# An attention and FFN layer on one core: the inputs of the opening in one packed array, and 72 warming products in place of 40

### What does this kernel compute?

```python
def reference(x, Wq, Wk, Wv, Wo, w_router, wq, ..., ln2_w):          # x: (2, 1024, 512) float32
    # layer 1: 16 heads of 128, a token sees the blocks of 64 tokens at most 2 blocks away
    q, k, v = split_heads(x @ Wq), split_heads(x @ Wk), split_heads(x @ Wv)   # W: (512, 2048)
    attn = softmax(q @ k.T / sqrt(128) + block_mask)
    x = layernorm(x + merge_heads(attn @ v) @ Wo)
    # layer 2: of each sequence the 128 tokens with the highest x @ w_router go through
    # rms-norm, causal attention with rope, and a gated FFN; the others pass unchanged
    x = layernorm(x + sparse_block(x, w_router, wq, ..., ln2_w))
    return x
```

### Which lines change?

`kernel()` builds one array, `opening`, that holds the four pieces of the first sequence and the two halves each of the first q and k weights, piece after piece, each as 128 lines in the order in which SBUF takes it: lines of 4 KB for a piece of x (2 KB before) and of 2 KB for a half of a weight (four runs of 512 bytes before). The raw halves of the weights now lie one behind the other in SBUF, and the splits read them there. Order and sizes of the loads stay. `WARM[0]` goes from 40 to 72.

```diff
-WARM = (40, 0, 0, 44, 20)
+WARM = (72, 0, 0, 44, 20)
...
+OPENING = (("x", 0), ("q", 0), ("k", 0), ("x", 1), ("x", 2), ("x", 3), ("q", 1), ("k", 1))
...
+        def raw_half(n, half):
+            return wraw[n][:, half * D:(half + 1) * D].rearrange("p (k n) -> p k n", k=KT)
+
+        def opening_piece(*name):
+            at, width = 0, 0
+            for piece in OPENING:
+                at, width = at + P * width, 2 * D if piece[0] == "x" else D
+                if piece == name:
+                    return opening[at:at + P * width].rearrange("(p n) -> p n", p=P)
...
-                    hi_part(of_half(wsp[slot_of[n]][0], half), of_half(wraw[n][:], half), "wfirst", n, half)
+                    hi_part(of_half(wsp[slot_of[n]][0], half), raw_half(n, half), "wfirst", n, half)
...
-                    lo_part(lo, of_half(wraw[n][:], half), hi, "wfirst", n, half)
+                    lo_part(lo, raw_half(n, half), hi, "wfirst", n, half)
...
-                    src = xt[b, k * P:(k + 2) * P, c * CH:(c + 1) * CH].rearrange("(k p) n -> p k n", p=P)
                     if b == 0:
-                        e.dma_start(yacc[:, 2 * p:2 * p + 2, :], src).then_inc(x_first_loaded[p].sem, 16)
+                        e.dma_start(yacc[:, 2 * p:2 * p + 2, :].rearrange("p k n -> p (k n)"), opening_piece("x", p)
+                                    ).then_inc(x_first_loaded[p].sem, 16)
                     else:
+                        src = xt[k * P:(k + 2) * P, c * CH:(c + 1) * CH].rearrange("(k p) n -> p k n", p=P)
...
-                    src = stream[n][1][:, :, half * HD:(half + 1) * HD]
-                    e.dma_start(of_half(wraw[n][:], half), src).then_inc(first_loaded[2 * n + half].sem, 16)
+                    e.dma_start(wraw[n][:, half * D:(half + 1) * D], opening_piece("qk"[n], half)
+                                ).then_inc(first_loaded[2 * n + half].sem, 16)
...
+    turned = np.swapaxes(inputs["L0_attn_hidden_states"], 1, 2)
+    arrays["xt"] = np.ascontiguousarray(turned[1])
+    pieces = []
+    for which, p in OPENING:
+        if which == "x":
+            k, c = 2 * (p % 2), p // 2
+            a = turned[0, k * P:(k + 2) * P, c * CH:(c + 1) * CH]
+        else:
+            a = np.asarray(inputs[f"L0_attn_W{which}"])[:, p * HD:(p + 1) * HD]
+        pieces.append(np.swapaxes(a.reshape(-1, P, a.shape[1]), 0, 1).reshape(-1))
+    arrays["opening"] = np.concatenate(pieces)
```

More of the change, by code:

```diff
@@ L594, with build @@
 TURN = {what: n for n, what in enumerate(IN_TURN)}
-def build(nc, x, xt, Wq, Wk, Wv, Wo, w_router, wq, wk, wv, wo, w_gate, w_up, w_down, ln1_w, ln2_w, bqkv, rope, out):
+def build(nc, x, xt, opening, Wq, Wk, Wv, Wo, w_router, wq, wk, wv, wo, w_gate, w_up, w_down, ln1_w, ln2_w, bqkv, rope, out):
     with ExitStack() as ctx:
@@ L2588 @@
         args.append(nc.dram_tensor(f"in_{name}", a.shape, mybir.dt.from_np(a.dtype), kind="ExternalInput").ap())
-    arrays["xt"] = np.ascontiguousarray(np.swapaxes(inputs["L0_attn_hidden_states"], 1, 2))
-    args.insert(1, nc.dram_tensor("xt", arrays["xt"].shape, F32, kind="ExternalInput").ap())
+    turned = np.swapaxes(inputs["L0_attn_hidden_states"], 1, 2)
[9 more added lines that the diff above has]
+    arrays["opening"] = np.concatenate(pieces)
+    for at, name in enumerate(("xt", "opening")):
+        args.insert(1 + at, nc.dram_tensor(name, arrays[name].shape, F32, kind="ExternalInput").ap())
     arrays["bqkv"] = np.concatenate([inputs[f"L0_ffn_b{which}"] for which in "qkv"])
```

### What did one profiled run look like?

One profiled execution on the slowest core, in us unless ns is written; L12 is line 12 of the kernel. 1 busy time (PEld: TensorE's weight loads), 2 busy tenths in 40 slices (PEclk: granted clock), 3 DMA queues, 4 the chain that ended last, 5 costly groups with the idle time before them and its releaser, 6 DMA issues.

```text
span 1211.4 us, 19371 instructions
## 1 busy us (share of the span) xinstructions
PE 1180.1 (97%) x6686; PEld 1029.3 (85%) x6686; DVE 903.3 (75%) x2483; ACT 623.0 (51%) x1449; POOL 517.9 (43%) x468
## 2 busy tenths in 40 slices
PE   8999999999999999999999999999999999999997
PEld 7988888898889898887888888889888985578986
DVE  5767767777777668987798978777777689978633
ACT  5644545454445445555555445444544554559663
POOL 3534444453444433566544445443444446200155
PEclk9999999999999999999999999999999999999999
DMA  7443434343434245364643343424335369536662
GB/s 245 99 106 87 80 74 94 78 90 75 81 71 100 65 78 118 83 157 103 165 103 83 89 94 73 110 55 101 66 83 112 82 122 300 201 127 190 193 218 96
DMA packets 252913, 137.62 MB, mean 114 GB/s; under 512 B 191680, under 2 KB 225472, under 8 KB 252816
## 3 DMA queue, kind: packets, MB, share of 16 engines
q1 hardware_dynamic: 246640, 124.59, 43.3%
q10 hardware_dynamic: 5760, 10.49, 2.6%
q0 software_dynamic: 416, 1.31, 0.3%
HBM read 81.30 MB, written 8.91 MB: 74 GB/s over the span
## 4 chain that ended last, share of the span: by engine, by line
PE 76%; DMA 8%; DVE 7%; POOL 4%; ACT 3%; issue 1%; ACTq 0%; POOLq 0%; DVEq 0%; SPq 0%
PE proj L1526 40%; PE y L1526 13%; PE o L1526 10%; PE s L1526 7%; DMA turned<-prob 5%; PE tp L1526 3%; PE s L1534 2%; ACT arena L1812 2%; DVE arena L2046 2%; POOL arena L2398 1%; PE o L1534 1%; POOL arena L2408 1%; DVE prob L2094 1%; DVE prob L2096 1%; PE proj L1534 1%
## 5 line engine op out<-in xcount | busy, mean ns | idle before, releaser
L1526 PE MATMUL proj<-arena 128*128 128x512 f32 (+1 forms) x3492 | 637.8, 334 | 9.6 <-DVE arena L2046 6.8
L1526 PEld LDWEIGHTS proj<-arena 128*128 128x128 f32 x3492 | 533.8, 190 | 75.9 <-DVE arena L2046 11.6
L2408 POOL TENSOR_SCALAR arena<-turned 128x384 fp32r<-128x384 f16 (+1 forms) x256 | 279.3, 1097 | 459.9 <-DMA turned<-prob 394.0
L1812 ACT ACTIVATE arena<-proj 128x512 fp32r<-128x512 f32 (+1 forms) x251 | 121.7, 487 | 212.3 <-PE proj L1526 184.7
L2398 POOL TENSOR_TENSOR arena<-wraw,arena 128x1024 fp32r<-128x1024 f32 x73 | 175.5, 2408 | 92.2 <-ACT arena L1812 92.0
L1526 PE MATMUL y<-arena 128*128 128x512 f32 x816 | 210.1, 393 | 1.9 <-POOL arena L2398 0.9
L2046 DVE TENSOR_TENSOR arena<-proj,arena 128x512 fp32r<-128x512 f32 (+1 forms) x251 | 136.6, 550 | 91.4 <-ACT arena L1812 90.3
L1526 PE MATMUL o<-arena 128*128 128x256 f32 (+3 forms) x978 | 169.3, 305 | 6.9 <-POOL arena L2408 6.1
L1869 ACT ACTIVATE arena<-turned 128x384 fp32r<-128x384 f16 (+1 forms) x256 | 123.5, 494 | 102.3 <-DMA turned<-prob 99.0
L1526 PEld LDWEIGHTS y<-arena 128*128 128x128 f32 x816 | 149.5, 189 | 31.0 <-DVE yacc L2131 1.8
L1526 PEld LDWEIGHTS o<-arena 128*128 128x128 f32 x978 | 149.3, 190 | 18.2 <-issue 5.5
(11 more groups left out here) (162 smaller groups left out, 972.1 us busy)
## 6 DMA issues: line engine op xcount, KB each, us to landing
wraw<-in_L_attn_Wv SPq DMA_DIRECT2D x16, 512.0 KB, 3.9
wraw<-in_L_attn_Wo SPq DMA_DIRECT2D x16, 512.0 KB, 4.1
wraw<-in_L_attn_Wq SPq DMA_DIRECT2D x15, 512.0 KB, 4.1
wraw<-in_L_attn_Wk SPq DMA_DIRECT2D x15, 512.0 KB, 4.2
turned<-prob SPq DMA_TRANSPOSE x256, 2.8
y_dram<-yacc ACTq DMA_DIRECT2D x16, 256.0 KB, 4.2
out<-works ACTq DMA_DIRECT2D x16, 256.0 KB, 4.2
wraw<-in_L_ffn_wq SPq DMA_DIRECT2D x8, 512.0 KB, 4.6
```

What stands on the lines that cost most here:

```text
L1526: ins = e.matmul(out_ap, l[a], r[b], start=first and i == 0 and j == 0, stop=final and i == n - 1 and j == 2, skip_group_check=skip)
L1812: e.activation(dst, src, ACT.Copy).then_inc(*S_.inc(*name, "hi"))
L2408: e.tensor_scalar(strided(pT[1], js[0] * 3 * P + (i - js[0] + 1) * P, 2 * P, n, P), tT[i % 2][:, n:2 * n, :], 1.0 / PROB_SCALE, None, ALU. ...
```

### How long did it take before?

| what | us |
|---|---|
| median of 3 runs | 1209.76 |
| lowest and highest run | 1205.08, 1210.97 |
| the profiled execution's own time | 1213.56 |
| its span in the profile | 1211.4 |
| TensorE products, busy | 1180.1 (97%) |
| VectorE, busy | 903.3 (75%) |
| ScalarE, busy | 623.0 (51%) |
| share of TensorE in the chain that ended last | 76% |
| share of DMA in that chain | 8% |

### Did it help?

New time over old: 0.9936, so faster.

| | before | after |
|---|---|---|
| median, us | 1208.88 (9 runs) | 1201.47 (9 runs) |
| lowest to highest, us | 1205.08 to 1213.21 | 1199.36 to 1204.11 |
| ratio after / before | | 0.9936, 95% interval 0.9922 to 0.9950 |
| the profiled execution's own time, us | 1213.56 | 1201.00 |
| its span, us | 1211.4 | 1198.8 |

The kernel became faster by 6 to 9.4 us; the forecast was 1206.5 us with a lower bound of 1201.5, which the new median just passes. The profiled execution of before was a long one, so the two spans lie 12.6 us apart where the medians lie 7.4 us apart.

The account below looks back on a forecast made before the run. The prediction took TensorE to bound the opening from its first product on; 2.8 us gained there, most lasting to the end, against 1209.76 us was given as 1206.5 us, range 1201.5 to 1211.0 us.

Parts of the forecast that it names:

- TensorE ran below its rate in the opening: The 24 q and k products of head 0 ran at a lower clock level; at full rate 5.5 us, not 8.62.
- the warming ends near 8.5 us and sets the start: Clock rises during the 72 warming products, which end near 8.5 us; splits are done by then, so warming sets the start.
- the forecast of 1 us: In the opening, longer lines bring x and the weight halves in sooner, perhaps by 1 us.
- these 2.8 us: Opening gain: head 0's 24 products end near 14.0 instead of 16.8 us; 1.7 us if warming lasts to 9.6 us.
- the time moves by the opening alone: After the opening, the chain stays with TensorE and most of the 2.8 us lasts to the end; little else intervenes.
- The way to a slower kernel that was named: Clock stays low during the 72: products start at 9.6 us, take 8.62 us, kernel ends at 1211.2 us; no separate chance.

### Why was the prediction wrong?

The main cause of the measured 7.4 us is not the opening. It is that the change puts 32 more products, each with its load of weights, into TensorE's stream of instructions, and so moves the points at which that stream is loaded; later waits for transposes become shorter, and the clock falls less often behind them. The runs show it from both sides. With the opening of the changed kernel kept, by 40 warming products of double width, the kernel took 1210.1 us and had a ratio to before of 1.0003: nothing was left of the gain. With a start of the real products as late as 12.1 us, 72 warming products of double width took 1205.0 us (ratio 0.9976) and 141 of the old width took 1209.3 us (1.0017).

That TensorE ran below its rate in the opening: right. The 24 products of head 0, predicted at 5.5 us, took 5.83 us in place of 8.62, and the clock rose during the warming. The Trainium skill, page "TensorE: Matmul & The Clock Gate", section "Part 1: The HAM clock gate (the "warmup" mystery)", says that the default state is throttled and that activity releases the throttle; the trace agrees, with 12 warming products per us early and 22 per us later.

That the warming ends near 8.5 us and sets the start: a small miss. It ended near 7.4 us, and the first real product started at 7.29 us. The first split of x started at 4.60 us in place of 5.49, so that load came 0.9 us sooner, as the forecast of 1 us had it. Head 0 was done by 12.96 us, not 14.0: 3.7 us gained in this pair of profiles, not 2.8.

That these 2.8 us are what a typical run gains in the opening: too much for the kernel before, which was read from one profile. A second profile of it took 7.16 us for the 24 products in place of 8.62, and a run with packing alone took 5.77. When the clock rises with 40 warming products differs from one execution to the next; with 72 it was up at the first product in all three profiles that had 72 of the old width (5.74, 5.83 and 6.07 us). So the 3.7 us of the first pair owe part of their size to a slow profile of before.

That the time moves by the opening alone: this is the step that failed. The prediction said that there is little else which a start 3 us earlier would meet, and put the rest of the kernel at nothing. That the 32 added products also move the rest of TensorE's instruction stream did not enter it, and this term is the larger one: the runs put it at 4 to 7 us, against 1 to 2 us for the opening. (The prediction's 2.8 us taken from 1209.76 us give 1207.0, not 1206.5 us, so the forecast was 0.5 us lower than its own sum.)

The size of that term is an estimate, 4 to 7 of the 7.4 us, and comes out in three ways. Between the kernel with 40 warming products of double width and the changed one the ratios differ by 0.0060 to 0.0067, or 7.2 to 8.1 us, of which 0.7 to 1.0 us is the later start: 6 to 7 us. Between 168 and 200 products, which are 40 and 72 with 128 more and so about one block more, the ratios differ by 0.0024 or 2.9 us, the medians by 1.9 us, in favour of 200, although that starts 2.15 us later: 4 to 5 us. By its parts: the mean granted clock is 0.9957 with 40 and 0.9984 with 72, and 0.0027 of 1208 us is 3.3 us; the idle time of TensorE from 20 to 1190 us is 18.27 us in the mean of five profiles with 40 or 168 products (15.6 to 19.5) and 15.95 us in five with 72 or 200 (15.0 to 17.2), 2.3 us less. Together 5.6 us.

What is left of the 7.4 us for the opening, 1 to 2 us, is a remainder and not a measurement: the two kernels that start the real products early with 40 warming products show no gain (1.0002 and 1.0003, each to about 0.0017 or 2 us). What the packed lines add to the warming is open too: packing alone measured 1.0002 (0.9985 to 1.0019), and warming alone 0.9959 (0.9945 to 0.9972) against 0.9936 (0.9922 to 0.9950) and 0.9943 (0.9925 to 0.9962) with both, and these intervals overlap.

How the number of products acts can be followed at one place. A block of 16 KB is loaded about every 127 products, so 32 products more shift every block by a quarter of a block against the work: in the five profiles with 40 or 168 products one is loaded when 171 products behind the warming have started, and in the five with 72 or 200 when 142 or 143 have. Near 65 us the kernels with 40 and 168 products have a block beside a transpose of probabilities, and TensorE waits 1.8 to 2.2 us for it; those with 72 and 200 have none within 6 us, and it waits 0.7 to 1.0 us. That 168 goes with 40 and 200 with 72 says that the place counts and not the number.

That the block holds up the transpose is shown by the landings. TensorE waits there, through GpSimd, for the first of two transposes that are issued one after the other. In the five profiles with 72 or 200 products the first lands 4.9 to 5.2 us after its issue and the second 4.1 to 4.5 us. In four profiles with 40 or 168, the block comes while both are in flight, and they take 6.2 to 6.5 and 5.5 to 5.8 us: 1.3 us more, about as much as TensorE waits longer. In the second profile of the kernel before, the block came 2.7 us ahead of the first one's issue; the transpose that was in flight then took 3.8 us in place of 2.8, and the two behind it were late as well (6.2 and 5.2 us). With 141 products, the block came 0.2 us before the first one landed: that one took 4.8 us, the second 5.6 us, and TensorE waited 0.57 us. So what counts here is which transfers are still to land when the block comes.

Near 546 us the wait is 2.1 to 3.0 us in five of the six profiles with 40, 141 or 168 products, 0.8 us in the sixth, and nothing in the five with 72 or 200, which have a wait of 0.6 to 1.0 us at 526 to 534 us instead; that chain was not followed, and neither was the sum over all blocks. How a block delays a transfer, by sharing the DMA engines for one, stays inferred.

The Trainium skill, page "Runtime: NRT & Kernel Launch", section "Instruction fetch mechanics", says that each engine's instructions come in blocks of 16 KiB or 256 instructions over a DMA queue of its own, and that the cost of crossing to the next is mostly hidden. The first agrees with 53 blocks for 6,718 products of two instructions each. The second does not hold for the whole kernel here, where the place of the blocks goes with an estimated 4 to 7 us, through other transfers. The Trainium skill, page "DMA: Bandwidth & Descriptors", section "Queues, rings and completion order", says that a DMA engine serves its queues in turn, a packet at a time; no run here shows which DMA engine a block was on.

The way to a slower kernel that was named, a clock that does not rise during the 72 products, did not come. A late start does cost what it delays: the products behind head 0 started 7.6 to 7.9 us later with 200 products than with 72 (both with the packed array), and the ratios differ by 0.0065 to 0.0072, 8 to 9 us.

### What carries over to other kernels?

A change that adds or drops instructions on an engine can move all later instruction loads of that engine, as here on TensorE, and with them waits that have nothing to do with the change: before the gain is put down to what was meant, run the same effect with the old number of instructions, and the old effect with the new number. With warming that lasted until the real products were ready, the first 24 products took nearly the same in three profiles (5.74 to 6.07 us); with 40 products they took 8.62, 7.16 and 5.77 us. A wait of 2 us in mid-kernel may cost more than itself: here the half clock behind it took 1.5 us more.

### What did the runs show of the hardware?

The same wait of TensorE was followed by half clock in some executions and not in others: behind 2.24 us and 1.99 us the granted clock fell to 0.50 and 18 products of 256 columns took 4.56 and 4.55 us in place of 3.02; behind 1.98 us and 1.77 us it did not fall. Elsewhere in these profiles it fell behind 1.81 us and not behind 2.18 us, so the length of the wait alone does not tell. The mean granted clock of a profile goes with the number of such stretches in mid-kernel: 0.996 in the two profiles with two of them, 0.997 in the three with one, 0.998 to 0.999 in the six with none. Over the runs it was 0.998 to 0.999 in nearly all with 72 products, 0.992 to 0.999 in those of the kernel before. And a block of 16 KB of instructions took 1.13 us on a DMA queue of its own, in a stretch where the DMA engines were 82% busy, and transposes in flight beside it landed about 1.3 us later than without it.
